# Attention loop: another PSUM plan, the second sequence's products in the context banks, the output projections in a bank of their own

## The chip, the cores and the metric

One NeuronCore of one Trainium2 chip runs the whole program. The metric is the device time of one execution in microseconds; three runs of the kernel before gave 1144.57, 1145.09 and 1146.99 us, median 1145.09. Five engines work side by side, each through its own list of instructions in order: TensorE (PE), VectorE (DVE), ScalarE (ACT), GpSimd (POOL) and SyncE (SP), which issues most DMAs. They meet only at semaphores.

## The reference

Eight sequences of 512 tokens, width 128. Three blocks follow one another: a token block (embedding, attention with softmax, feed-forward), four layers of causal linear attention with feed-forward, and a mixture of eight experts. The change lies in the linear attention. Cut to what matters, one layer of it is:

```
h = layer_norm(x); q, k, v = split(h @ wq), split(h @ wk), split(h @ wv)     # 8 heads of 16
q = softmax(q) / 4;  k = exp(k)
context = cumsum over buckets of 64 tokens of (k^T v), shifted by one bucket
ksum    = cumsum over buckets of sum(k), shifted by one bucket
D   = ksum . q;      att = (q @ context) / max(D, 0.001)
x   = x + att @ wo + bo
x   = x + gelu(layer_norm(x) @ w1 + b1) @ w2 + b2
```

## The kernel before, in words

Sequences go in pairs: four pairs, and in each pair sequence `s` = 0 and 1. In an attention layer a prologue does queries, keys, values and contexts of pair 0; then a loop, written out for each engine (`with pe.Fori(1, PAIRS) as pair`, and the same on `dve`, `act` and `pool`), makes three passes. A pass does the front of pair p (norm transposes, queries, keys/values, contexts, query transposes) and the back of pair p-1 (products, attended transposes, output projection, residual, statistics). After it the back of pair 3 is done, in with the start of the layer's feed-forward. The order within a pass is written by hand for each engine; nothing plans it at run time.

The steps, by name. On PE: `later_norm` transposes the normalised tiles; `queries`, `keys_values`, `contexts` (64-row products of exponentiated keys with values, one for each bucket), `query_transposes`, `products` (L1409; queries by summed contexts, 16 matmuls of 144 columns in the trace), `attended_transposes`, `output` (L1423). All transposes are recorded at line 263. On DVE: `attended` (L866, starts with the copy at L871, ends with the multiplications at L877) divides the products by the denominators; `queries` (L847; maximum at L851, subtraction at L852) prepares the softmax; `attn_residual` calls `residual` (L812, addition at L815), which adds the output projection to x; `masked` (L856; L860, L863) masks the contexts by head; `x_stats` (bn_stats at L618 to the variance at L630) is the statistics for the next norm. On ACT: `exp_queries` (L1157), `keys_values` (L1151 and L1152, twice), `transposed` (L1161, copies out of a transpose bank), `affine` (L1065), `prepare_next` (L1081). On POOL: `contexts` (L458, the running sum over buckets, six additions), `back_rstd` (L319 to L321), `attn_front` (L330, adds `bo` to x), and ahead of the loop a split of the weights (L358, L361).

PSUM has eight banks. Before, 0 and 1 (`TB`) hold the transposes and also the output projections of their sequence; 2 and 7 (`QB`) the queries; 3 and 4 (`KVB`) keys and values of either sequence, and the products of either sequence; 5, 6 and 7 (`GB`) the contexts. After the loop the last products go to banks 3, 4 and 5, 6 (`LAST_OB`). Who may write a bank again is told by semaphores: `t_free[s]` counts residuals, `att_ready[s]` the attended tiles, `cm_ready[s]` the masked contexts, `ctx_ready[s]` POOL's sums, `qs_ready[s]` the queries read out, `v_ready[s]` the keys and values read out.

## Time and profile before

| | |
|---|---|
| median of three runs | 1145.09 us (1144.57 to 1146.99) |
| the profiled execution | 1147.19 us, its span 1145.4 us |
| PE, DVE, ACT, POOL busy | 1051.7, 871.3, 722.7, 657.4 us |
| mean granted PE clock | 0.987 of full speed |

The span is from the first to the last instruction that the profiler saw; times in rows are counted from its start. Busy is the time in which an engine had an instruction at work. PE's instructions overlap and their ends are modelled, so its busy time is no measure of its peak. In a timeline row the figures are the start, the length, the engine, the line, the operation, the tile written and those read, and the count of merged instructions; in square brackets stands how long the engine was idle before it and which instruction ended that.

### The profile page before, as it was taken

Reading aid. Unit: us, or ns where it says so; the run is one execution under the profiler, and the core shown is the slowest. Engines: PE = TensorE matmul, PEld = TensorE weight load, DVE = VectorE, ACT = ScalarE, POOL = GpSimd, SP = SyncE. Lnnn points to the kernel's source line nnn. Section 1 sums busy time; section 2 is a strip of 40 time slices with the busy share of each in tenths; the row PEclk is TensorE's granted clock in tenths of the full one; section 3 lists DMA queues with packets and bytes.
Section 4 is the critical chain, followed back from the end, with each engine's and each line's share of the span. In section 5 each row is a group of like instructions: output and inputs, shape, how many; then the busy total and the mean of one; then the engine's idle time right before and its main releaser. Section 6 shows DMA issues by size and latency. Waiting matters only on the chain.

```text
span 1145.4 us, 19566 instructions
## 1 busy us (share of the span) xinstructions
PE 1051.7 (92%) x5408; PEld 751.3 (66%) x5408; DVE 871.3 (76%) x2428; ACT 722.7 (63%) x1280; POOL 657.4 (57%) x961
## 2 busy tenths in 40 slices
PE   5998888698998899898998989899999999999998
PEld 3766655576667766776667756576767666676765
DVE  2777888888766886588757773488888888888886
ACT  2333555465565545655565645588888788888886
POOL 7633367775318642475318641477776767677755
PEclk9999999799999999999999999999999999999999
DMA  5100000000000010000000000000000000000000
GB/s 169 36 0 0 0 1 19 1 0 12 26 19 1 0 38 0 20 0 12 25 19 1 0 1 0 1 1 10 1 9 0 9 0 9 6 3 9 0 10 9
DMA packets 9329, 13.74 MB, mean 12 GB/s; under 512 B 1344, under 2 KB 6848, under 8 KB 9152
## 3 DMA queue, kind: packets, MB, share of 16 engines
q1 hardware_dynamic: 8256, 11.08, 3.2%
q0 software_dynamic: 1024, 2.10, 0.7%
q8 instruction: 19, 0.31, 0.1%
q14 instruction: 30, 0.25, 0.1%
HBM read 11.08 MB, written 2.10 MB: 12 GB/s over the span
## 4 chain that ended last, share of the span: by engine, by line
PE 66%; DVE 15%; issue 9%; POOL 6%; ACT 2%; DVEq 0%; DMA 0%; POOLq 0%; ACTq 0%
PE ps L1552 12%; PE ps L1335 7%; PE ps L263 5%; PE ps L1515 5%; PE ps L1516 5%; PE ps L1517 5%; PE ps L1426 3%; PE ps L1385 2%; PE ps L1305 2%; PE ps L1306 2%; PE ps L1307 2%; PE ps L1531 2%; PE ps L1530 2%; PE ps L1532 2%; DVE st L618 2%
## 5 line engine op out<-in xcount | busy, mean ns | idle before, releaser
L1222 ACT ACTIVATE ps<-ps,c_moe 128x512 f32<-128x512 f32 x256 | 169.1, 661 | 61.5 <-DVE hT L998 59.9
L998 DVE TENSOR_TENSOR hT<-ps,rb 128x512 f32<-128x512 f32 x256 | 175.3, 685 | 38.2 <-PE ps L1517 32.6
L1223 ACT ACTIVATE pr<-hT,c_moe 128x512 f32<-128x512 f32 x256 | 182.8, 714 | 0.0
L1335 PE MATMUL ps<-g,w_f 128*128 128x512 f32 x320 | 164.3, 595 | 0.0
L1515 PE MATMUL ps<-x_hi,w_up_hi 128*128 (+1 forms) x256 | 157.8, 616 | 1.6 <-issue 1.6
L1107 ACT ACTIVATE g<-ps,w_f 128x512 f32<-128x512 f32 x160 | 108.2, 689 | 61.6 <-PE ps L1307 61.3
L319 POOL TENSOR_TENSOR st_ve<-st_var,eps_t 128x4 f32<-128x4 f32 x80 | 16.7, 209 | 196.8 <-DVE st_var L630 196.8
L458 POOL TENSOR_TENSOR cm<-cm 128x136 f32<-128x136 f32 x192 | 91.0, 474 | 64.9 <-DVE cm L863 51.4
L1305 PE MATMUL ps<-x_hi,w_hi 128*128 128x512 f32 x160 | 101.7, 636 | 12.6 <-DVE x_lo L649 12.6
L1516 PE MATMUL ps<-x_lo,w_up_hi 128*128 (+1 forms) x256 | 100.7, 393 | 0.0
L1517 PE MATMUL ps<-x_hi,w_up_lo 128*128 (+1 forms) x256 | 100.7, 393 | 0.0
L1017 DVE TENSOR_TENSOR kT<-ps,pr 128x512 f32<-128x512 f32 x128 | 87.8, 686 | 8.8 <-ACT pr L1223 6.9
L1017 DVE TENSOR_TENSOR qT<-ps,pr 128x512 f32<-128x512 f32 x128 | 87.7, 685 | 8.8 <-ACT pr L1223 7.2
L568 POOL TENSOR_TENSOR hid_hi<-kT,one_t 128x512 fp32r<-128x512 f32 x56 | 58.3, 1041 | 62.4 <-DVE kT L1017 62.4
L815 DVE TENSOR_TENSOR x<-ps,x 128x512 f32 (+1 forms) x64 | 44.0, 688 | 62.8 <-PE ps L263 51.1
L1552 PE MATMUL ps<-qT,w_down 128*128 128x512 f32 x176 | 90.0, 593 | 0.1
L1552 PE MATMUL ps<-kT,w_down 128*128 128x512 f32 x144 | 74.3, 597 | 1.9 <-ACT yT L1216 1.0
L571 POOL TENSOR_TENSOR hid_lo<-kT,hid_hi 128x512 fp32r<-128x512 f32 x56 | 73.0, 1304 | 4.4
L1515 PEld LDWEIGHTS ps<-x_hi,w_up_hi 128*128 128x128 f32 x256 | 48.4, 189 | 38.9 <-issue 34.5
L1065 ACT ACTIVATE hT<-ps,w_f 128x512 f32<-128x512 f32 x40 | 31.0, 778 | 66.2 <-PE ps L263 66.1
L263 PEld LDWEIGHTS ps<-con,n 128*128 128x128 f32 x352 | 43.0, 145 | 45.4 <-issue 41.3
L1516 PEld LDWEIGHTS ps<-x_lo,w_up_hi 128*128 128x128 f32 x256 | 48.4, 189 | 36.5 <-issue 32.6
(164 smaller groups left out, 2619.7 us busy)
## 6 DMA issues: line engine op xcount, KB each, us to landing
w_f<-ffn_w SPq DMA_DIRECT2D x5, 515.5 KB, 3.3
w_up<-moe_up SPq DMA_DIRECT2D x4, 512.0 KB, 3.6
out<-h_tok SPq DMA_DIRECT2D x8, 256.0 KB, 2.3
w_down<-moe_down SPq DMA_DIRECT2D x1, 1280.0 KB, 10.3
w_la<-attn_w SPq DMA_DIRECT2D x4, 257.0 KB, 2.7
w_dn<-moe_dn SPq DMA_DIRECT2D x4, 192.0 KB, 4.1
x<-emb,idx POOLq DMA_INDIRECT x32, 2.6
pos_sb<-pos SPq DMA_DIRECT2D x1, 256.0 KB, 2.9
```

The costliest lines, as they stand in the source:

```text
L263: last = pe.transpose(bank(dst)[:, t * P:(t + 1) * P], src_tile(t), ident)
L998: dve.tensor_tensor(z2[u % 2][:, :], bank(MZB[u % 4]), rb[:, turn(b)], ALU.mult).then_inc(mz2_ready, 1)
L1017: dve.tensor_tensor(hid[u % 4][:, :], bank(MZB[u % 4]), g2[u % 2][:, :], ALU.add).then_inc(mh_ready, 1)
L1107: act.activation(g[u % 4][:, :], bank(ZB[u % 4]), ACT.Gelu, bias=w_f[:, c:c + 1]).then_inc(g_ready, 1)
L1222: act.activation(bank(MZB[u % 4]), bank(MZB[u % 4]), ACT.Gelu, bias=b1)
L1223: act.activation(g2[u % 2][:, :], z2[u % 2][:, :], ACT.Gelu, bias=b1).then_inc(mg_ready, 1)
L1305: pe.matmul(dst, w1_hi[:, w], h_hi[s], start=True, stop=False)
L1335: ins = pe.matmul(bank(YB[s]), w_f[:, FF + j * P:FF + (j + 1) * P], g[u % 4][:, :], start=(j == 0), stop=(j == J - 1))
L1515: pe.matmul(dst, w_up_hi[:, w], x1_hi[:, turn(b)], start=True, stop=False)
L1516: pe.matmul(dst, w_up_hi[:, w], x1_lo[:, turn(b)], start=False, stop=False)
L1517: pe.matmul(dst, w_up_lo[:, w], x1_hi[:, turn(b)], start=False, stop=True).then_inc(mz_ps, 1)
L1552: ins = pe.matmul(bank(MYB), w_down[:, w:w + P], hid[u % 4][:, :], start=(u == 0), stop=(u == E * J - 1))
```

## The change

The first sequence's products stay in banks 3 and 4, the second's go to 5 and 6, in the loop and after it (`OB`); each tile's 144 columns now begin at column 0 or 256 of a bank. Output projections in the loop go to bank 2 (`WOB`), those after the loop stay in the transpose banks. PE's order in a pass becomes: products 1 behind the queries, attended transposes 0, keys/values 0, output 0, contexts 0, keys/values 1, attended transposes 1, query transposes 0, contexts 1, output 1, query transposes 1. Waits follow the banks: `queries` for sequence 0 wait for the residual of sequence 1 a pass earlier, `contexts` for sequence 0 wait for `att_ready[1]`, `output` of sequence 1 waits for `t_free[0]`, in the loop `query_transposes` no longer wait for `t_free`, and the next norm's transposes after the loop (bank 2) wait for `t_free[1]`. DVE's order in a pass ends residual 0, masked 0, statistics 0, masked 1, residual 1, statistics 1. ACT does both query exponentials ahead of keys/values 0. POOL does both context sums ahead of both `back_rstd`. The two multiplications of `attended` become one. The core of the diff:

```diff
--- before.py
+++ after.py
@@ -188,7 +188,7 @@
         TB = [0, 1]
         UB = [[2, 3, 4], [5, 6, 7]]
         QB, KVB, GB = [2, 7], [3, 4], [5, 6, 7]
-        LAST_OB = [3, 5]
+        OB, WOB = [3, 5], 2
         FIRST_NB = [2, 7]
         ZB, YB = [2, 3, 4, 5], [6, 7]
         MZB, MTB, MYB, GTB, GLB = [0, 1, 2, 3], 4, 5, 6, 7
@@ -494,6 +494,7 @@
                     front, back = steps(pair, "la_front"), steps(pair - 1, "la_back")
                     for s in range(2):
                         contexts(pair, front, s)
+                    for s in range(2):
                         back_rstd(pair - 1, back, s)
                     front.close()
                     back.close()
@@ -809,10 +810,10 @@
                 tok_ff(pair)
             tok_ff(PAIRS - 1, last=True)
 
-            def residual(stp, s, pair):
+            def residual(stp, s, pair, src):
 
                 xs_ = x[:, tiles(pair, s), :]
-                stp.done(dve.tensor_tensor(xs_, bank(TB[s]).rearrange("p (t q) -> p t q", t=T), xs_, ALU.add))
+                stp.done(dve.tensor_tensor(xs_, bank(src).rearrange("p (t q) -> p t q", t=T), xs_, ALU.add))
                 dve.memset(mark[s][:, :], 0.0).then_inc(t_free[s], 1)
 
             def x_stats(stp, s, pair, k):
@@ -863,27 +864,25 @@
                     dve.tensor_tensor(cm[s][:, NB - 2, 0:CW], bank(GB[2])[:, 0:CW], head_mask,
                                       ALU.mult).then_inc(cm_ready[s], 1)
 
-                def attended(pair, stp, s, at=KVB[0]):
+                def attended(pair, stp, s):
 
                     dve.wait_ge(o_ps[s], layer * PAIRS + pair + 1)
-                    o = ps[:, at:at + 2, 0:2 * OW].rearrange("p b (t c) -> p b t c", c=OW)
-                    by_head = "p (b t h) -> p b t h"
-                    stp.done(dve.tensor_copy(qeps[s][:, :].rearrange(by_head, b=2, t=2), o[:, :, :, CW:OW]))
-                    stp.done(dve.tensor_tensor(den[s][:, :].rearrange(by_head, b=2, t=2), o[:, :, :, P:CW],
-                                               qeps[s][:, :].rearrange(by_head, b=2, t=2), ALU.max))
+                    o = ps[:, OB[s]:OB[s] + 2, :].rearrange("p b (t c) -> p (b t) c", t=2)
+                    by_head = "p (t h) -> p t h"
+                    stp.done(dve.tensor_copy(qeps[s][:, :].rearrange(by_head, t=T), o[:, :, CW:OW]))
+                    stp.done(dve.tensor_tensor(den[s][:, :].rearrange(by_head, t=T), o[:, :, P:CW],
+                                               qeps[s][:, :].rearrange(by_head, t=T), ALU.max))
                     stp.done(dve.reciprocal(rden[s][:, :], den[s][:, :]))
-                    for i in range(2):
-                        r = rden[s][:, 2 * i * HEADS:2 * (i + 1) * HEADS].rearrange("p (t h) -> p t h", h=HEADS)
-                        ins = dve.tensor_tensor(att[s][:, 2 * i:2 * i + 2, :].rearrange("p t (h d) -> p t h d", d=DH),
-                                                o[:, i, :, 0:P].rearrange("p t (h d) -> p t h d", d=DH),
-                                                r.unsqueeze(3).broadcast_to([P, 2, HEADS, DH]), ALU.mult)
-                    ins.then_inc(att_ready[s], 1)
-
-                def attn_residual(pair, stp, s):
+                    dve.tensor_tensor(att[s][:, :, :].rearrange("p t (h d) -> p t h d", d=DH),
+                                      o[:, :, 0:P].rearrange("p t (h d) -> p t h d", d=DH),
+                                      rden[s][:, :].rearrange(by_head, t=T).unsqueeze(3).broadcast_to(
+                                          [P, T, HEADS, DH]), ALU.mult).then_inc(att_ready[s], 1)
+
+                def attn_residual(pair, stp, s, src):
                     a = layer * PAIRS + pair
                     dve.wait_ge(wo_ps[s], a + 1)
                     dve.wait_ge(bo_added[s], a + 1)
-                    residual(stp, s, pair)
+                    residual(stp, s, pair, src)
 
                 def k_of(pair):
                     return layer * (2 * PAIRS) + pair + PAIRS
@@ -897,7 +896,7 @@
 
                 def ff_sum(stp, layer, pair, s):
                     dve.wait_ge(yT_ps[s], layer * PAIRS + pair + (PAIRS + 1))
-                    residual(stp, s, pair)
+                    residual(stp, s, pair, TB[s])
 
                 def ff_stats(stp, layer, pair, s):
                     x_stats(stp, s, pair, layer * (2 * PAIRS) + pair + 2 * PAIRS)
@@ -946,18 +945,20 @@
                     queries(pair, front, 0)
                     queries(pair, front, 1)
                     attended(pair - 1, back, 1)
-                    for s in range(2):
-                        attn_residual(pair - 1, back, s)
-                        masked(pair, s)
-                        x_stats(back, s, pair - 1, k_of(pair - 1))
+                    attn_residual(pair - 1, back, 0, WOB)
+                    masked(pair, 0)
+                    x_stats(back, 0, pair - 1, k_of(pair - 1))
+                    masked(pair, 1)
+                    attn_residual(pair - 1, back, 1, WOB)
+                    x_stats(back, 1, pair - 1, k_of(pair - 1))
                     front.close()
                     back.close()
                 stp = steps(PAIRS - 1, "la_back")
                 for s in range(2):
-                    attended(PAIRS - 1, stp, s, LAST_OB[s])
+                    attended(PAIRS - 1, stp, s)
                     ff_split(0, s)
                 for s in range(2):
-                    attn_residual(PAIRS - 1, stp, s)
+                    attn_residual(PAIRS - 1, stp, s, TB[s])
                     x_stats(stp, s, PAIRS - 1, k_of(PAIRS - 1))
                 stp.close()
 
@@ -1169,14 +1170,14 @@
                 with act.Fori(1, PAIRS) as pair:
                     for s in range(2):
                         affine(w_la, 4 * P, k_of(pair), s, TB[s])
+                    exp_queries(pair, 0)
                     transposed(pair - 1, 0, aT_ps, aT, aT_ready)
-                    exp_queries(pair, 0)
+                    exp_queries(pair, 1)
                     keys_values(pair, 0)
-                    exp_queries(pair, 1)
                     prepare_next(pair, 0)
+                    keys_values(pair, 1)
+                    transposed(pair - 1, 1, aT_ps, aT, aT_ready)
                     transposed(pair, 0, qT_ps, qT, qT_ready)
-                    transposed(pair - 1, 1, aT_ps, aT, aT_ready)
-                    keys_values(pair, 1)
                     prepare_next(pair, 1)
                     transposed(pair, 1, qT_ps, qT, qT_ready)
                 act.wait_ge(d_f, layer * 16 + 32)
@@ -1372,6 +1373,8 @@
 
                 def queries(pair, s, later):
                     pe.wait_ge(hT_ready[s], k_of(pair) + 1)
+                    if s == 0 and later:
+                        pe.wait_ge(t_free[1], k_of(pair))
                     if s == 1 and later:
                         pe.wait_ge(cm_ready[1], layer * PAIRS + pair)
                     for t in range(T):
@@ -1387,11 +1390,13 @@
                         if t % 2:
                             ins.then_inc(kv_ps[s], 1)
 
-                def contexts(pair, s):
+                def contexts(pair, s, later=False):
 
                     pe.wait_ge(v_ready[s], layer * PAIRS + pair + 1)
                     if s == 0:
                         pe.wait_ge(qs_ready[1], layer * PAIRS + pair + 1)
+                        if later:
+                            pe.wait_ge(att_ready[1], layer * PAIRS + pair)
                     else:
                         pe.wait_ge(cm_ready[0], layer * PAIRS + pair + 1)
                     for u in range(NB - 1):
@@ -1403,27 +1408,27 @@
 
                 def query_transposes(pair, s):
                     pe.wait_ge(eq_ready[s], layer * PAIRS + pair + 1)
-                    pe.wait_ge(t_free[s], k_of(pair) + 1)
                     transposes(pe, TB[s], lambda t: eq[s][:, t * P:(t + 1) * P]).then_inc(qT_ps[s], 1)
 
-                def products(pair, s, at=KVB[0]):
+                def products(pair, s):
 
                     pe.wait_ge(qT_ready[s], layer * PAIRS + pair + 1)
                     pe.wait_ge(ctx_ready[s], layer * PAIRS + pair + 1)
                     for u in range(NB):
                         t, r = u // 2, BUCKET * (u % 2)
                         ctx_u = zero_ctx[:, :] if u == 0 else cm[s][:, u - 1, :]
-                        ins = pe.matmul(bank(at + t // 2)[r:r + BUCKET, (t % 2) * OW:(t % 2 + 1) * OW],
+                        c = (t % 2) * 2 * P
+                        ins = pe.matmul(bank(OB[s] + t // 2)[r:r + BUCKET, c:c + OW],
                                         qT[s][:, u * BUCKET:(u + 1) * BUCKET], ctx_u, start=True, stop=True)
                     ins.then_inc(o_ps[s], 1)
 
                 def attended_transposes(s):
                     transposes(pe, TB[s], lambda t: att[s][:, t, :]).then_inc(aT_ps[s], 1)
 
-                def output(pair, s):
+                def output(pair, s, dst):
                     pe.wait_ge(aT_ready[s], layer * PAIRS + pair + 1)
                     for t in range(T):
-                        ins = pe.matmul(bank(TB[s])[:, t * P:(t + 1) * P], aT[s][:, t * P:(t + 1) * P],
+                        ins = pe.matmul(bank(dst)[:, t * P:(t + 1) * P], aT[s][:, t * P:(t + 1) * P],
                                         w_la[:, 3 * P:4 * P], start=True, stop=True)
                     ins.then_inc(wo_ps[s], 1)
 
@@ -1443,6 +1448,7 @@
                 keys_values(1)
                 for s in range(2):
                     contexts(0, s)
+                    pe.wait_ge(t_free[s], k_of(0) + 1)
                     query_transposes(0, s)
                 with pe.Fori(1, PAIRS) as pair:
                     a = layer * PAIRS + pair
@@ -1451,29 +1457,30 @@
                     later_norm(pair, 1)
                     queries(pair, 0, True)
                     queries(pair, 1, True)
+                    products(pair - 1, 1)
                     pe.wait_ge(att_ready[0], a)
                     attended_transposes(0)
                     keys_values(0)
-                    pe.wait_ge(v_ready[0], a + 1)
-                    products(pair - 1, 1)
-                    output(pair - 1, 0)
-                    contexts(pair, 0)
+                    pe.wait_ge(qs_ready[0], a + 1)
+                    output(pair - 1, 0, WOB)
+                    contexts(pair, 0, True)
+                    keys_values(1)
+                    attended_transposes(1)
                     query_transposes(pair, 0)
-                    pe.wait_ge(att_ready[1], a)
-                    attended_transposes(1)
-                    keys_values(1)
-                    output(pair - 1, 1)
                     contexts(pair, 1)
+                    pe.wait_ge(t_free[0], k_of(pair) + 1)
+                    output(pair - 1, 1, WOB)
                     query_transposes(pair, 1)
 
                 k, f = layer * (2 * PAIRS) + 2 * PAIRS, layer * PAIRS + PAIRS
                 pe.wait_ge(n_ready[0], k + 1)
+                pe.wait_ge(t_free[1], k)
                 transposes(pe, FIRST_NB[0], lambda t: n[0][:, t, :]).then_inc(nT_ps[0], 1)
                 pe.wait_ge(n_ready[1], k + 1)
                 pe.wait_ge(cm_ready[1], layer * PAIRS + PAIRS)
                 transposes(pe, FIRST_NB[1], lambda t: n[1][:, t, :]).then_inc(nT_ps[1], 1)
                 for s in range(2):
-                    products(PAIRS - 1, s, LAST_OB[s])
+                    products(PAIRS - 1, s)
                 for s in range(2):
                     pe.wait_ge(att_ready[s], layer * PAIRS + PAIRS)
                     attended_transposes(s)
@@ -1481,7 +1488,7 @@
                 pe.wait_ge(w1_split, layer + 2)
                 for s in range(2):
                     ff_up(f, s)
-                    output(PAIRS - 1, s)
+                    output(PAIRS - 1, s, TB[s])
 
                 def ff(pair, **which):
                     feed_forward(layer * (2 * PAIRS) + pair + 2 * PAIRS, layer * PAIRS + pair + PAIRS, **which)
```

## Rows read from the trace of the kernel before

**Rows 1.** The page, first part: busy us, share of the span, instructions.

```profile
PE 1051.7 (92%) x5408; PEld 751.3 (66%) x5408; DVE 871.3 (76%) x2428; ACT 722.7 (63%) x1280; POOL 657.4 (57%) x961
```

**Rows 2.** Busy time by stretch: one loop pass; the start of the third layer.

```profile
core 0: us, PE busy (x) PEld busy (x) DVE busy (x) ACT busy (x) POOL busy (x), PEclk, DMA share, GB/s
365.93:382.91 16.98, 15.36 (x132) 13.03 (x132) 13.54 (x47) 10.39 (x24) 10.94 (x21) 1.00 0.00 0
472.00:478.00 6.00, 4.87 (x34) 4.04 (x34) 2.87 (x10) 3.49 (x9) 3.71 (x8) 0.72 0.00 0
```

**Rows 3.** Timeline of one pass, second layer, all engines.

```profile
365.93 0.19 DVE L871 COPY qeps<-ps 128x32 f32<-128x32 f32 x1 [0.17 <-issue]
...
366.77 0.75 DVE L877 TENSOR_TENSOR nrm<-ps,rden 128x256 f32<-128x256 f32 x2
...
367.44 0.68 DVE L851 TENSOR_REDUCE qmax<-ps 128x32 f32<-128x512 f32 x1
...
368.88 0.63 ACT L1157 ACTIVATE pr<-pr 128x512 f32<-128x512 f32 x1
369.42 0.37 ACT L1151 ACTIVATE yT<-ps 128x256 f32<-128x256 f32 x1
369.48 0.69 DVE L852 TENSOR_TENSOR pr<-ps,qmax 128x512 f32<-128x512 f32 x1
...
370.28 0.38 ACT L1152 ACTIVATE v<-ps 128x256 f32<-128x256 f32 x1
...
370.71 0.34 PE L1416 MATMUL ps<-zero_ctx,qT 128*64 128x144 f32 x1 [0.75 <-ACT v L1152]
...
371.96 0.19 DVE L871 COPY qeps<-ps 128x32 f32<-128x32 f32 x1 [1.79 <-PE ps L1416]
...
372.93 1.19 PE L1400 MATMUL ps<-v,yT 64*128 64x136 f32 x14
373.47 0.68 DVE L815 TENSOR_TENSOR x<-ps,x 128x512 f32 x1
374.19 0.58 DVE L860 TENSOR_TENSOR cm<-ps,con 128x408 f32<-128x408 f32 x1
...
374.42 0.63 PE L263 MATMUL ps<-con,pr 128*128 128x128 f32 x4 [0.30 <-DVE mark L816]
...
375.32 1.89 PE L1385 MATMUL ps<-w_la,hT 128*128 128x256 f32 x8
375.39 0.29 DVE L618 BATCH_NORM_STATS2 st<-x 128x6 f32 x1
...
377.25 0.45 DVE L630 SCALAR_TENSOR_TENSOR st_var<-st_m,st_dd 128x4 f32<-128x4 f32 x1
...
378.26 0.69 DVE L815 TENSOR_TENSOR x<-ps,x 128x512 f32 x1 [0.56 <-PE ps L1426]
...
379.26 1.07 DVE L860 TENSOR_TENSOR cm<-ps,con 128x408 f32<-128x408 f32 x2 [0.18 <-PE ps L1400]
```

**Rows 4.** VectorE's timeline, second layer: the other starts of `attended` for sequence 0.

```profile
347.98 0.19 DVE L871 COPY qeps<-ps 128x32 f32<-128x32 f32 x1 [2.08 <-PE ps L1416]
...
382.91 0.19 DVE L871 COPY qeps<-ps 128x32 f32<-128x32 f32 x1
...
399.68 0.18 DVE L871 COPY qeps<-ps 128x32 f32<-128x32 f32 x1
```

**Rows 5.** GpSimd's timeline, first pass of the second layer.

```profile
348.08 3.23 POOL L458 TENSOR_TENSOR cm<-cm 128x136 f32<-128x136 f32 x6
...
356.23 2.51 POOL L330 TENSOR_TENSOR x<-x,bo 128x512 f32 x2
358.68 3.25 POOL L458 TENSOR_TENSOR cm<-cm 128x136 f32<-128x136 f32 x6
```

**Rows 6.** TensorE's timeline, end of the second layer's loop.

```profile
397.67 0.63 PE L263 MATMUL ps<-con,n 128*128 128x128 f32 x4 [0.40 <-DVE cm L863]
```

**Rows 7.** TensorE's timeline, start of the third layer.

```profile
473.89 1.98 PE L1400 MATMUL ps<-v,yT 64*128 64x136 f32 x14 [1.13 <-DVE cm L863]
```

## The prediction

> **What bounds the kernel now.** I read the page first, then the busy time by stretch, then the chain of waits and the timeline of one pass of the attention loop. The page has TensorE (PE) busy for 1051.7 us and VectorE (DVE) for 871.3 us of 1145.4 [rows 1]; that average says little, because the diff touches only the attention loop, which makes three passes in each of four layers. One pass of 16.98 us holds 15.36 us of PE, 13.54 of DVE, 10.39 of ScalarE (ACT) and 10.94 of GpSimd (POOL), at the full granted clock [rows 2]. So no engine is full, and the pass is set by a loop of waits. The reader is to follow it in [rows 3], all of it in the second layer. I count from A0, the start of `attended` for sequence 0 (365.93), and write A1, R, M, S for `attended` of sequence 1, the residual, the masking and the statistics.
>
> A0 takes 1.51 us, the queries of sequence 0 start at 367.44 and those of sequence 1 end at 369.48 + 0.69 = 370.17. ACT turns keys and values of sequence 0 over from 369.42 to 370.66, and only then does PE start the second sequence's products (370.71, after 0.75 idle behind that ACT step). DVE has waited 1.79 us for them when A1 starts at 371.96. Output projection 0 and contexts 0 follow the products on PE (2.22 us from the products' start to the start of contexts 0, which then take 1.19). R0 is at 373.47, M0 at 374.19. PE waits 0.30 for R0 to free the transpose bank, S0 starts at 375.39, R1 has 0.56 us of idle before it (output projection 1), M1 0.18 (contexts 1), and after S1 the next A0 starts at 382.91 [rows 3, 4]. The three periods of this layer are 365.93 - 347.98 = 17.95, then 16.98, then 399.68 - 382.91 = 16.77, together 51.70 us [rows 3, 4].
>
> **The change part by part.** *Products of sequence 1 into the context banks.* They no longer share the two key/value banks with the first sequence's, so on PE they go right behind the queries, ahead of keys/values and no longer behind v of sequence 0. The same PE work, moved: DVE's wait of 1.79 us before A1 goes, and A1 follows the queries directly. What is late next: the masking of sequence 0, because contexts 0 still need v.
>
> *ACT's order.* Both query exponentials now stand ahead of keys/values. That is a cost: v of sequence 0, ready 4.73 us after A0 now (370.66), waits for the second one. Queries end 1.51 + (370.17 - 367.44 = 2.73) = 4.24 after A0, less 0.06 for `attended` (below): 4.18. An exponential holds ACT for 0.54 us (368.88 to 369.42), the key/value step takes 1.24: v at 4.18 + 0.04 + 0.54 + 1.24 = 6.0 after A0, 1.3 later than now [rows 3]. But nothing but contexts 0 is left behind it: 0.05 + 1.19 + 0.05 and M0 starts at 7.3, against 374.19 - 365.93 = 8.26 now. A1 and R0 lie before that in DVE's queue and end at 4.12 + 1.51 + 0.72 = 6.35, so DVE idles about 0.95 there.
>
> *DVE's order M0, S0, M1, R1, S1.* From M0 to S0 1.20, S0 to its last operation's end 377.70 - 375.39 = 2.31: M1 could start at 10.85. It needs contexts 1: PE from contexts 0 (start 6.05) takes about 1.14, keys/values 1 for 1.73 (1.89 with its drain), two sets of transposes of 0.45 each (374.42 to 375.32 for two), so 9.85; v of sequence 1 is then ready (the last half of the keys/values drains at 9.1, ACT needs two steps of 0.3 to 0.38 behind it, 9.8). Contexts 1 end 1.2 later and M1 starts at 11.1. R1 follows at 12.3 (its output projection, about 1.0 behind contexts 1, ends at 12.1: just in time), 0.72 later S1, 2.45 to the next A0 (now 3.65 from M1's start, 379.26 to 382.91, of which 1.20 is masking). Sum: 7.3 + 1.2 + 2.31 + 0.25 + 1.2 + 0.72 + 2.45 = 15.45. So a pass of 15.5 instead of 16.98, a gain of 1.5 [rows 3, 4].
>
> *Output projections in bank 2.* The transpose banks need no wait for R any more: the 0.30 of PE idle goes. Instead output 1 waits for R0 (done at 6.4, wanted at 11), and the next queries 0 wait for R1 (done 2.4 before the next A0, wanted about 0.6 before it): covered by 4 and 1.8 us; were the cover gone, each us would be a us on PE's queue.
>
> *`attended` in one multiplication.* Two of 128x256, 0.75 together, become one of 128x512; the queries' subtraction of that size, also from PSUM, takes 0.69 [rows 3]. Between 0.37 lost and 0.37 saved (a half of the 0.75) I take the 0.06 of the nearest row.
>
> *POOL's order.* Both context sums go ahead of both rstd steps. Sums 1 start with M1's end (12.4), take 3.23 [rows 5] and end 0.2 after the next A0; PE comes to products 1 about 1.2 after that A0: contexts 1 leave its queue at 11.0, then output 1, query and norm transposes, products 0, norm transposes and two queries, each of an output's size (1.0 + 0.45 + 0.45 + 1.13 + 0.45 + 2.1), make 16.6. The rstd of sequence 0 comes 3 us later; its next reader is the following pass's statistics, over 6 us away. No DMA and no instruction of the SP queue moves.
>
> *First pass of a layer.* Here the cover is gone. The prologue is unchanged, so A0 is too. POOL starts the sums of sequence 1 at 348.08 and ends them at 351.31, 3.33 after A0 [rows 4, 5]. Products 1, now at the head of PE's work, wait for that; behind them queue attended transposes 0, keys/values 0, output 0 and contexts 0: 3.37 + 1.13 + 0.45 + 1.73 + 1.1 puts contexts 0 at 7.75, M0 at 8.95, M1 at 12.75, the next A0 at 17.1. Gain 17.95 - 17.1 = 0.8. POOL's bias and weight-split steps before sums 0 of this pass (358.68, [rows 5]) are 10.7 after A0; the sums end at 361.9, before PE needs them near 362.5.
>
> *End of the loop.* The next norm's transposes go to bank 2, so they wait for R1. It ends 13.1 after A0; two transposes of about 0.5 (0.56 from 397.67 to the products, [rows 6]) and products 0 of 1.2 give 15.45, so the last A0 comes at 15.45, not at the 15.25 that DVE alone would allow (the last pass has no way back: 16.77 against 16.98). Gain 1.3. A1 behind it still stands behind the split that precedes it.
>
> Sum for a layer: 0.8 + 1.5 + 1.3 = 3.6. The other layers run the same loop (12 passes in all), and I take them alike: 14 us. Feed-forward and expert phases keep their length and start earlier. The profiled execution took 1147.19 us, its span 1145.4 and 1.79 around it; 14 us less is 1133.2. It lay 2.1 above the median of the runs, 1145.09, so the median I forecast is 1131.
>
> **The rivals.** *B, half the gain.* PE, 15.36 busy in 16.98, is pressed into 15.5 with almost nothing spare. If transposes, loop return and the tight places above (contexts 1, output 1) each slip by a few tenths, a pass is 16.2 and the first gains nothing: 0 + 0.8 + 0.6 a layer, 5.6 in all, 1139.5. For it: four waits that come within 0.3 us of each other. Against: each is a single slip, not a chain.
>
> *C, slower: products 1 wait for POOL in every pass.* What the first pass shows becomes the rule. It decides once sums 1 end later than about 1.2 after A0; PE's whole queue stands behind. Were POOL to reach them only after an rstd step, as now (about 1.0: half of what its 10.94 leaves over 2 x 3.23 and 2.51, [rows 2, 5]), and the bias additions (2.51), they would end at 0.2 + 3.5 = 3.7, 0.4 later than in the first pass, and a pass would take 17.5: 12 x 17.5 = 210 against 4 x 51.7 = 206.8, 1148. Against: sums 1 stand directly behind sums 0, which end 0.5 before M1 does.
>
> *D, slower: the clock.* From 472 to 478 us, at the start of the third layer, the granted clock was 0.72, that is the lower level (1.2 GHz) for part of it [rows 2], and the contexts took 1.98 us instead of 1.19 [rows 3, 7]. PE had stood idle ahead of it. If one such stretch of contexts and two sets of transposes (0.8 + 2 x 0.45) fell into each pass, that would be 12 x 1.7 = 20 us against 14 gained: 1151. The loop runs at 1.00 with its idle of 0.75 and 0.30, and the change leaves fewer gaps, save in the first pass. The Trainium skill, TensorE: Matmul & The Clock Gate, section "A second HAM failure mode: psum-queue depth-cycling", speaks against the change here: work that goes round through PSUM banks each pass can let PE idle so often that its clock swings between the levels. By that rule case D would hold; the trace so far disagrees with it inside the loop.
>
> *E, more.* PE becomes the only bound: 15.36 in all twelve passes against a mean of 17.23, 22.4 us, 1122.7. For it: the chain above has only 0.1 over PE's busy time. Against: the first pass's wait is certain.
>
> *F, no change.* The late v costs what the early products give, the change does nothing in the end: 1145.
>
> **How the numbers follow.** Forecast 0.62, B 0.15, E 0.09, C 0.05, F 0.05, D 0.04. A measurement of this kernel can tell 0.2% (2.3 us) from no change. Faster is forecast, B and E, 0.86; within, F, 0.05; slower, C and D, 0.09. The forecast's own range is 1127 to 1136 (0.3 us on each of twelve passes, and one stretch of low clock more or less at a layer's start, 1.7). The range for 8 in 10 reaches to B's and E's places: 1123 to 1141.
>
> **What would show it.** Right: 15.5 from A0 to A0 in the second pass; no DVE wait before A1; a DVE wait near 1 us before M0, ended by contexts 0; PE's products 1 directly behind the queries, waiting about 1 us for POOL in the first pass only; v of sequence 0 6.0 after A0. Wrong: products 1 waiting for POOL in every pass, M1 or R1 waiting over 0.5 us for PE, the last A0 waiting for R1's release by over 0.5, or a lower granted clock inside the loops.

## The result, and the profile after

The changed kernel takes 1136.55 us (median of four runs, 1135.45 to 1137.61), the kernel before 1145.18 beside it: a ratio of 0.9913, 95% interval 0.9898 to 0.9928. A later series gave 1135.59 against 1146.64, 0.9902 (0.9884 to 0.9920). It is faster, by 8.6 to 11 us, and lies inside the range of 1123 to 1141; the forecast was 1131, and the time lies 0.55 us beyond the forecast's own range, which ended at 1136.

The first part of the page after, to hold against [rows 1], with busy time, share of the span and instructions:

```profile
span 1135.7 us, 19550 instructions
PE 1053.1 (93%) x5408; PEld 756.9 (67%) x5408; DVE 869.2 (77%) x2396; ACT 720.4 (63%) x1280; POOL 656.1 (58%) x961
```

Hardly any work went away: DVE has 32 instructions fewer (the halved multiplication, 4 x 4 x 2), and PE is busy 1.4 us longer. The gain is idle time. Busy time by stretch after, the same pass of the second layer as in [rows 2]:

```profile
365.30:380.66 15.36, 15.13 (x134) 13.21 (x133) 13.24 (x44) 10.18 (x25) 10.91 (x21) 1.00 0.00 0
```

Now 15.36 us hold 15.13 of PE: 1.62 of idle before, 0.23 after. The timeline of that pass, all engines, answers [rows 3]; A0 is the first line and the last is the next A0:

```profile
365.30 0.19 DVE L872 COPY qeps<-ps 128x32 f32<-128x32 f32 x1 [0.16 <-issue]
...
366.14 0.69 DVE L876 TENSOR_TENSOR nrm<-ps,rden 128x512 f32<-128x512 f32 x1
...
366.65 0.34 PE L1421 MATMUL ps<-zero_ctx,qT 128*64 128x144 f32 x1
...
369.40 0.18 DVE L872 COPY qeps<-ps 128x32 f32<-128x32 f32 x1
...
370.84 0.39 ACT L1153 ACTIVATE v<-ps 128x256 f32<-128x256 f32 x1
...
371.22 0.69 DVE L816 TENSOR_TENSOR x<-ps,x 128x512 f32 x1 [0.30 <-PE ps L1431]
371.29 1.19 PE L1405 MATMUL ps<-v,yT 64*128 64x136 f32 x14 [0.23 <-ACT v L1153]
...
372.51 1.07 DVE L861 TENSOR_TENSOR cm<-ps,con 128x408 f32<-128x408 f32 x2 [0.48 <-PE ps L1405]
...
373.72 0.29 DVE L619 BATCH_NORM_STATS2 st<-x 128x6 f32 x1
...
376.43 1.07 DVE L861 TENSOR_TENSOR cm<-ps,con 128x408 f32<-128x408 f32 x2 [0.42 <-PE ps L1405]
...
377.64 0.69 DVE L816 TENSOR_TENSOR x<-ps,x 128x512 f32 x1
...
377.79 3.25 POOL L458 TENSOR_TENSOR cm<-cm 128x136 f32<-128x136 f32 x6 [0.69 <-DVE cm L864]
...
380.66 0.19 DVE L872 COPY qeps<-ps 128x32 f32<-128x32 f32 x1 [0.15 <-issue]
```

PE takes the products of sequence 1 at 366.65 with no bracket behind them: neither the queries nor POOL hold them up. A1 (369.40) has no wait, where before it had 1.79. VectorE's three remaining waits are 0.30 for output 0, 0.48 for contexts 0 and 0.42 for contexts 1; the 0.23 of PE ahead of contexts 0 is the late v.

The first pass of this layer, a row of TensorE's with its wait, three of VectorE's, and POOL's sums against [rows 5]:

```profile
351.57 0.31 PE L1421 MATMUL ps<-zero_ctx,qT 128*64 128x144 f32 x1 [0.89 <-POOL cm L458]
```

```profile
348.11 0.19 DVE L872 COPY qeps<-ps 128x32 f32<-128x32 f32 x1 [2.06 <-PE ps L1421]
...
352.80 0.19 DVE L872 COPY qeps<-ps 128x32 f32<-128x32 f32 x1 [0.48 <-PE ps L1421]
...
356.14 0.69 DVE L816 TENSOR_TENSOR x<-ps,x 128x512 f32 x1 [1.80 <-PE ps L1431]
```

```profile
348.21 3.21 POOL L458 TENSOR_TENSOR cm<-cm 128x136 f32<-128x136 f32 x6
...
358.80 3.22 POOL L458 TENSOR_TENSOR cm<-cm 128x136 f32<-128x136 f32 x6
```

And the end of the loop, TensorE's rows after, to hold against [rows 6]:

```profile
393.87 1.09 PE L263 MATMUL ps<-con,n 128*128 128x128 f32 x8 [0.59 <-DVE mark L817]
...
396.54 0.31 PE L1421 MATMUL ps<-zero_ctx,qT 128*64 128x144 f32 x1 [0.44 <-POOL cm L458]
```

The next A0 comes at 396.14. So the three passes take 17.19, 15.36 and 15.48 us, where [rows 3, 4] have 17.95, 16.98 and 16.77. I call the stretch from a layer's first A0 to its fourth its loop: 48.56, 48.03, 48.00 and 48.37 us after, 51.47, 51.70, 51.41 and 51.53 before. The four loops shrank by 206.11 - 192.96 = 13.15 us, the span only by 1145.4 - 1135.7 = 9.7. What is outside the loops grew from 939.29 to 942.74. It is the same code in both kernels, but for the last pair's steps behind the fourth A0 (one multiplication for two, the place of the products in PSUM, one wait). These cost nothing: from the fourth A0 of the first layer to the first of the second, at full clock in both, it takes 77.02 us before and 76.94 after.

Where it grew: 3.12 us ahead of the first loop, -1.07 between the loops, 1.40 behind the last. Busy time by stretch, from 12 us to the first A0 (the granted clock is the third figure from the end of a row), before and after:

```profile
12.00:219.49 207.49, 174.65 (x895) 121.62 (x896) 163.22 (x548) 87.81 (x174) 109.51 (x188) 0.95 0.08 25
```

```profile
12.00:222.61 210.61, 178.78 (x893) 124.83 (x894) 162.42 (x548) 88.05 (x174) 109.13 (x189) 0.94 0.08 25
```

The same matmuls take 178.78 us instead of 174.65, at a mean clock lower by 0.01. Windows of 4 us show one of the places: the stretch from 126 to 130 us was granted 0.60 in the kernel after (first row) and 1.00 in the kernel before (second row).

```profile
126.00:130.00 4.00, 3.18 (x8) 2.54 (x9) 3.83 (x20) 1.42 (x3) 0.41 (x2) 0.60 0.00 0
```

```profile
126.00:130.00 4.00, 3.72 (x15) 2.74 (x16) 3.83 (x22) 2.72 (x5) 0.95 (x2) 1.00 0.00 0
```

PE came to both from the same 2.27 us of idle, for VectorE's split of the activations: after it the clock stood at the lower level in one execution, not in the other. The matmul behind that idle starts at 126.28 before and at 126.82 after, so 0.54 of the 3.12 us is there ahead of any low clock that either trace shows.

### The profile page after: what moved, and what is told of

Same layout as the page of the kernel before. It is cut to its first block, busy times and chain, and to the rows that moved or that the text cites. A ratio compares the mean times of both kernels' runs of the same rounds, so it can differ in the third digit from the quotient of the medians.

```text
span 1135.7 us, 19550 instructions
## 1 busy us (share of the span) xinstructions
PE 1053.1 (93%) x5408; PEld 756.9 (67%) x5408; DVE 869.2 (77%) x2396; ACT 720.4 (63%) x1280; POOL 656.1 (58%) x961
## 4 chain that ended last, share of the span: by engine, by line
PE 59%; issue 15%; DVE 12%; POOL 11%; ACT 2%; POOLq 1%; DMA 0%; DVEq 0%; ACTq 0%
PE ps L1559 12%; PE ps L1336 5%; PE ps L1522 5%; PE ps L1523 5%; PE ps L1524 5%; PE ps L263 4%; POOL cm L458 4%; POOL rstd L320 2%; PE ps L1538 2%; PE ps L1388 2%; PE ps L1537 2%; PE ps L1539 2%; PE ps L1306 2%; PE ps L1405 2%; PE ps L1307 2%
## 5 line engine op out<-in xcount | busy, mean ns | idle before, releaser
L319 POOL TENSOR_TENSOR st_ve<-st_var,eps_t 128x4 f32<-128x4 f32 x80 | 17.1, 214 | 197.6 <-DVE st_var L631 197.5
```

## The experiments

One table holds the traces, as the verdicts rest on the same sums: the four loops; what is outside; and, outside, the time at the lower clock (windows of about 4 us, each its length x (1 - granted clock) x 2, as the lower level is half of the upper). The median and the ratio to the kernel before beside it follow. Where a pass is quoted, it is one of the second layer, if nothing else is said.

| kernel | loops | outside | low clock | median | ratio (95%) |
|---|---|---|---|---|---|
| before | 206.11 | 939.29 | 29.7 | 1145.18 | 1 |
| after | 192.96 | 942.74 | 36.2 | 1136.55 | 0.9913 (0.9898-0.9928) |
| before_again | 206.36 | 938.54 | 34.3 | 1146.64 | 1 |
| after_again | 192.45 | 940.65 | 35.9 | 1135.59 | 0.9902 (0.9884-0.9920) |
| before_filled | 205.98 | 940.12 | 15.8 | 1147.72 | 1.0005 (0.9995-1.0014) |
| after_filled | 193.43 | 941.67 | 25.9 | 1136.84 | 0.9909 (0.9892-0.9925) |
| products_late | 223.5 | 941.1 | 39.8 | 1166.3 | 1.0161 (1.0144-1.0178) |
| residual_first | 206.22 | 937.98 | 29.6 | 1147.37 | 1.0005 (0.9995-1.0014) |
| out_in_transpose_banks | 204.06 | 941.14 | 36.7 | 1149.04 | 1.0016 (1.0007-1.0026) |
| products0_first | 192.46 | 938.34 | 28.4 | 1132.7 | 0.9878 (0.9861-0.9894) |
| act_kv_first | 191.82 | 942.88 | 39.4 | 1136.03 | 0.9904 (0.9889-0.9919) |
| pool_prologue | 190.87 | 943.83 | 40.1 | 1134.38 | 0.9888 (0.9873-0.9903) |
| pool_old | 196.67 | 938.03 | 26.1 | 1138.03 | 0.9930 (0.9915-0.9946) |
| better | 187.4 | 941.5 | 41.4 | 1130.29 | 0.9849 (0.9835-0.9862) |

**Does the time outside belong to the change?** Both kernels once more (before_again, after_again, no edit), and both with PE's long idles filled with transposes of the identity whose result nobody reads: 12 ahead of a token feed-forward's first matmul, 48 and 40 ahead of the contexts in the first layer's prologue.

```diff
+                        filler(ZB[u % 4], 12)
                     pe.wait_ge(h_split[s], f + 1)
```

> The kernel before, word for word, for a second trace. Theory 1 (the change saves 13 us in the loops, and about 4 us of it are missing in the total only because of stretches in which TensorE's granted clock is low, outside the loops, and these fall differently from execution to execution): the three passes of a layer again take 51.4 to 51.7 us, but the start of the first layer's loop, 219.5 us in the first trace, is elsewhere by 1 us or more, and so is the count of low-clock stretches between 120 and 220 us. Theory 2 (the change itself costs some 4 us outside the loops): 219.5 again, within 0.5.

> The changed kernel, word for word. Loops again 48.0 to 48.6 us a layer by both theories. Theory 1: the first loop starts at another time than 222.6 us, by 1 us or more. Theory 2: at 222.6 again within 0.5.

> The kernel before, with transposes of the identity that nobody reads, put where TensorE idles: 12 of them ahead of each wait for the split input in the token block's feed-forward, 48 and 40 ahead of the two sequences' contexts at the start of the first attention layer. They should keep the granted clock at its upper level there. Theory 1: the granted clock is 1.00 from 120 to 220 us, the first loop starts 2 to 4 us earlier than 219.5, the whole is 2 to 4 us faster than the kernel before. Theory 2 says nothing of this kernel alone.

> The changed kernel with the same idle transposes at the same places. Theory 1: the first loop starts within 0.7 us of where it does in the kernel before with the same filling, the whole is 4 to 7 us faster than the changed kernel, and 12 to 14 us faster than the filled kernel before (ratio to the kernel before about 0.986). Theory 2: still only 8 to 9.5 us between the two filled kernels.

The loops repeat to 0.5 us; the outside moved by 0.75 (before) and 2.1 us (after) with no edit at all, and the first loop started 1.4 and 2.8 us earlier, as theory 1 wanted. So the loops' gain is the change's (13.15, then 13.91), and the outside wanders. It doesn't wander evenly, though: after is longer there in all three pairs, by 3.45, 2.11 and 1.55 us. The fillers missed their forecasts: before_filled is no faster than before, and 10.9 us lie between the filled kernels, neither 12 to 14 nor 8 to 9.5. They lowered the low-clock time (34.3 to 15.8, 35.9 to 25.9) and saved nothing, and a row of before_filled shows a reason: some of them stand where PE had no idle to fill.

```profile
138.46 1.47 PE L1302 MATMUL ps<-con 128*128 128x128 f32 x12
```

Around these twelve, VectorE's splits lie 6.86 us apart (136.38 to 143.24), without them in before 5.54 (135.87 to 141.41), at full clock in both. Filling therefore doesn't say what a stretch of low clock costs; the unfilled traces bear on it, further down.

**What hangs on the early products?** products_late puts products 1 back behind v of sequence 0, and leaves all else.

```diff
                     queries(pair, 1, True)
-                    products(pair - 1, 1)
...
                     keys_values(0)
+                    pe.wait_ge(v_ready[0], a + 1)
+                    products(pair - 1, 1)
```

> The changed kernel, but the second sequence's products stand on TensorE where they stood before, behind the keys and values of sequence 0 and the wait for v; banks, other orders and the rest as in the change. Theory 1 (the gain of the loops is the products' early place: attended 1 must be done before contexts 0, which take over its banks): v 6.0 us after A0, products to 7.25, attended 1 to 8.8, contexts 0 only then, the masking at 10.1 instead of 7.3: a pass of about 18, a layer's loop near 54 us, slower than the kernel before (51.5). Rival (the early place is worth only its own 1.1 us on TensorE): a pass of 16.5, a layer 49.5.

The second pass of the second layer takes 19.14 us (373.85 to 392.99), and the kernel 1.6% more than the kernel before. The pass's timeline, all engines:

```profile
379.38 0.39 ACT L1153 ACTIVATE v<-ps 128x256 f32<-128x256 f32 x1
...
379.83 0.34 PE L1421 MATMUL ps<-zero_ctx,qT 128*64 128x144 f32 x1 [2.01 <-ACT v L1153]
...
381.18 0.19 DVE L872 COPY qeps<-ps 128x32 f32<-128x32 f32 x1 [3.15 <-PE ps L1421]
...
383.07 1.73 PE L1405 MATMUL ps<-v,yT 64*128 64x136 f32 x14
```

With v later (two exponentials ahead of it on ACT) and PE's products still behind it, PE is idle for 2.01 us and A1 waits 3.15, not 1.79. This is also the only kernel with the lower clock inside its loops (elsewhere under 0.4 us at a loop's edge): 10.1 us of it, in three of the twelve passes. The pass above is one of them, and its contexts take 1.73 instead of 1.19. The same pass of the third layer, at clock 1.00, takes 18.23 us, 1.27 more than the kernel before's 16.96; the other 0.9 of the 19.14 goes with the clock. TensorE's row of that pass in the third layer shows a second cost:

```profile
516.91 1.16 PE L1405 MATMUL ps<-v,yT 64*128 64x136 f32 x14 [0.64 <-DVE nrm L876]
```

The contexts wait 0.64 us for A1 to read the products out of their banks. So without the early products the rest of the change is a loss. How much of it is ACT's order and how much the shared banks was not run apart; act_kv_first, below, shows what ACT's order costs in the changed kernel.

**DVE's order.** residual_first puts R1 back ahead of M1.

```diff
+                    attn_residual(pair - 1, back, 1, WOB)
                     masked(pair, 1)
-                    attn_residual(pair - 1, back, 1, WOB)
```

> The changed kernel, but VectorE does residual 1 ahead of masked 1, as before. Theory 1 (the chain through VectorE sets the pass): residual 1 waits for output 1, which stands behind contexts 1 on TensorE, to 12.1 us after A0 instead of 10.85, the masking behind it: a pass of 16.4 instead of 15.4, a layer 51 instead of 48.0. Rival (TensorE, 15.2 to 15.4 busy in a pass, sets it): VectorE has room, a pass of 15.4 to 15.6, a layer 48 to 48.5.

The loops are at 206.22, and the whole gain is gone. Two rows of the second pass, PE and then DVE:

```profile
367.85 0.31 PE L1421 MATMUL ps<-zero_ctx,qT 128*64 128x144 f32 x1 [0.99 <-POOL cm L458]
...
379.13 0.69 DVE L816 TENSOR_TENSOR x<-ps,x 128x512 f32 x1 [1.62 <-PE ps L1431]
```

R1 waits 1.62 us for output 1, which PE does behind contexts 1, while M1 could have run. And M1 later makes POOL's sums later: products 1 wait 0.99 for them in the second pass too. That is rival C's place; the order M1, R1 is what keeps it away.

**The bank of the output projections.** out_in_transpose_banks writes them to the transpose banks, as before; the query transposes wait for R again.

```diff
-                    output(pair - 1, 1, WOB)
+                    output(pair - 1, 1, TB[1])
...
+                    pe.wait_ge(t_free[s], k_of(pair) + 1)
```

> The changed kernel, but the loop's output projections go to the transpose banks as before, with the query transposes waiting for the residuals again; nothing uses bank 2 besides the queries. Theory 1 (the own bank is needed only because residual 1 now stands late): query transposes 0 wait for nothing, query transposes 1 wait for residual 1, done 13.1 us after A0 and wanted at 12.0: a pass of 16.3 to 16.6, a layer 50.5. Rival (the bank is worth the 0.30 us of idle seen before): a pass of 15.7, a layer 49.

Passes of 16.57 and 16.84, the loops only 2 us under before, and the median even 0.16% above it: its ten executions had 41.5 us of low clock on the mean (span x (1 - granted clock) x 2), before beside them 30.7, and that goes with it. TensorE's row of the second pass, then VectorE's next A0:

```profile
380.75 0.63 PE L263 MATMUL ps<-con,pr 128*128 128x128 f32 x4 [1.12 <-DVE mark L817]
```

```profile
383.17 0.19 DVE L872 COPY qeps<-ps 128x32 f32<-128x32 f32 x1 [0.51 <-PE ps L1420]
```

The transposes' wait of 0.30 in [rows 3], there for R0, is 1.12 for R1 in the new order, which puts R1 behind M1 in DVE's queue. A bank of its own is worth 1.2 us in the second pass and 11.1 us in all loops, though the prediction booked it at 0.30 a pass.

**POOL's order.** pool_old does sums 0, rstd 0, sums 1, rstd 1 again.

```diff
                         contexts(pair, front, s)
-                    for s in range(2):
                         back_rstd(pair - 1, back, s)
```

> The changed kernel, but in the loop GpSimd does sums 0, rstd 0, sums 1, rstd 1, as before. Theory 1: rstd 0 ends about 13.4 us after A0, masked 1 at 12.4, so sums 1 come 1.0 later, 1.2 after the next A0, just when TensorE wants them: a pass longer by 0.0 to 0.3, a layer 48 to 48.9. Rival (GpSimd's order is what lets the early products run): sums 1 a full rstd step late on TensorE's path, a pass longer by 1.0 or more, a layer 51.

The second pass takes 15.77, 0.41 more than after; expected were 0 to 0.3. POOL's and TensorE's rows:

```profile
377.54 3.22 POOL L458 TENSOR_TENSOR cm<-cm 128x136 f32<-128x136 f32 x6
```

```profile
365.67 0.31 PE L1420 MATMUL ps<-zero_ctx,qT 128*64 128x144 f32 x1 [0.35 <-POOL cm L458]
```

Sums 1 start 1.0 us later by the rstd step (13.48 after A0, not 12.49), and products 1 wait 0.35 in the second pass of layers 2 to 4 (1.10 in the first layer): rival C's mechanism at a small price. Undoing this step alone lengthened the loops by 196.67 - 192.96 = 3.7 us.

**Three steps further.** products0_first does the last products of sequence 0 ahead of the next norm's transposes, which wait for R1. act_kv_first does keys/values 0 ahead of the second exponential on ACT, as before the change. pool_prologue does both sums ahead of the rstd steps in a layer's prologue too. better has all three.

```diff
+                products(PAIRS - 1, 0)
                 pe.wait_ge(n_ready[0], k + 1)
                 pe.wait_ge(t_free[1], k)
...
-                for s in range(2):
-                    products(PAIRS - 1, s)
+                products(PAIRS - 1, 1)
```

```diff
+                    keys_values(pair, 0)
                     exp_queries(pair, 1)
-                    keys_values(pair, 0)
```

```diff
                     contexts(0, stp, s)
+                for s in range(2):
                     if first:
                         tower_rstd(tok, PAIRS - 1, s)
```

> The changed kernel, but after the loop the products of sequence 0 stand ahead of the two sets of norm transposes, so they don't wait behind residual 1 (0.6 us of TensorE idle there in the trace). Theory 1 (the last pass ends with this wait): the last pass 15.2 instead of 15.5, a layer's loop 0.3 shorter, 1.2 us in all. Rival (the next step, sums 1 on GpSimd or the split input, takes it back): the last pass 0.3 shorter, but attended 1 as late as before, nothing in all.

> The changed kernel, but ScalarE turns keys and values 0 over ahead of the second query exponential, as before. Theory 1 (VectorE's chain sets the pass, and v is on it): v some 0.4 us earlier, contexts 0 no longer wait for it (0.2 us of TensorE idle there in a pass), a pass of 15.2 instead of 15.36, a layer's loop 47.6 instead of 48.0. Rival (the exponential moved back is itself late for something): query transposes 0 or 1 wait, a pass of 15.4 or more.

> The changed kernel, but at a layer's start GpSimd does the context sums of both sequences ahead of the rstd steps between them, so sums 1 end 1.5 us earlier. Theory 1 (the first pass is long because the products of sequence 1 head TensorE's work and wait 0.9 us for sums 1): no wait there, the first pass of layers 2 to 4 16.3 instead of 17.2 to 17.5, a layer 47.1, 2.5 us in all; layer 1, where TensorE comes later, unchanged. Rival (the first pass is long because GpSimd's queue holds the weight split and the bias ahead of sums 0 of that pass): first pass unchanged within 0.2.

> The changed kernel with three edits together: both context sums ahead of the rstd steps at a layer's start, keys and values 0 ahead of the second exponential on ScalarE, and products 0 ahead of the norm transposes behind the loop. Theory 1: a layer's loop 46.3 to 46.8 us, 186 to 188 in all four instead of 192.5, the time 1129 to 1132 in a series in which the changed kernel takes 1135 to 1137 (ratio to the kernel before 0.984 to 0.988). Rival (TensorE is the bound already): 190 or more in the loops, 1133 or more.

products0_first: the last pass of the second layer takes 15.13, not 15.48, and what follows takes it back nowhere between the loops (76.92, 78.31 and 77.00 us, where after has 76.94, 78.30 and 77.02). Its loops are only 0.5 us shorter than after's, as the first layer's first pass took 17.87, not 17.20; the rest of its lead lies outside. act_kv_first: the second pass takes 15.11, not 15.36, which is what the late v cost. So ACT's new order doesn't pay. The loops of act_kv_first are 0.6 to 1.1 us shorter than after's and its time is the same, as the outside lies at 942.88. pool_prologue was half right: the first pass of layers 2 to 4 takes 16.74 to 17.04 and not 16.3, and that of the first layer, where nothing was expected, fell from 17.20 to 16.39. POOL's rows in the second layer show what is next there:

```profile
355.00 2.50 POOL L330 TENSOR_TENSOR x<-x,bo 128x512 f32 x2
357.46 6.42 POOL L458 TENSOR_TENSOR cm<-cm 128x136 f32<-128x136 f32 x12
```

Sums 0 stand behind the bias and weight-split steps, and now end barely when PE wants them (0.17 of wait at 360.84). With all three the loops take 187.4 us, and 1130.29 us is the fastest time of this study; its interval of 0.9835 to 0.9862 lies below both of the changed kernel's. A pass of better, by stretch:

```profile
362.39:377.50 15.11, 14.83 (x132) 13.10 (x132) 13.24 (x45) 9.99 (x24) 10.92 (x21) 1.00 0.00 0
```

## Why the prediction came out as it did

**The chain of the pass held.** In us after A0, forecast and measured (365.30 taken off the rows):

| | forecast | measured |
|---|---|---|
| v of sequence 0 | 6.0 | 5.93 |
| contexts 0 start | 6.05 | 5.99 |
| M0 | 7.3 | 7.21 |
| S0 | 8.5 | 8.42 |
| M1 | 11.1 | 11.13 |
| R1 | 12.3 | 12.34 |
| next A0 | 15.45 | 15.36 |
| the first pass | 17.1 | 17.19 |
| the last pass | 15.45 | 15.48 |

The single multiplication took the 0.69 of its neighbour. PE waited 0.89 us for POOL in the first pass (about 1 was forecast), and the last pass was held by R1's release as worked out (0.59 us of wait, with A0 late by 0.28). One wait lay elsewhere: the 0.95 before M0 came as 0.30 before R0, for output 0, and 0.48 before M0. The sum had R0 directly behind A1, with no term for output 0, which stands behind keys/values 0 on PE and ends 5.75 us after A0 (371.05). It changed nothing, as M0 was set by contexts 0 all the same.

**The layers were not quite alike.** The second layer gained 51.70 - 48.03 = 3.67 (3.6 was forecast), the others 2.91, 3.41 and 3.16; the first layer's first pass gained only 0.19. There products 0 wait for POOL's sums 0, which the prediction, taking the layers alike, had ending before PE needs them:

```profile
237.84 0.31 PE L1421 MATMUL ps<-zero_ctx,qT 128*64 128x144 f32 x1 [1.17 <-POOL cm L458]
```

Loops: 13.15 us against 14.

**The step that failed is "Feed-forward and expert phases keep their length".** Of the profiled execution's 1137.52 us, 4.3 above the 1133.2 of the sum, 3.45 are outside the loops and 0.85 in them. Of the 3.45 only 0.33 (1.40 - 1.07) is in the phases that the step names; 3.12 is ahead of the first loop, which the sum held fixed without naming it. The length outside isn't fixed even for one kernel, and goes with the low clock: over the twelve traces without fillers it runs from 937.98 to 943.83 us with 26.1 to 41.4 us at the lower level, correlation 0.84, and a straight line through them rises by 0.33 us for each us of low clock. The 6.5 us more of it in after than in before are worth 2.2 us by that line, an estimate; 1.3 stay as scatter (the points lie 1.1 us about the line). The other executions have a time and a mean granted clock on record, and they don't agree on the price: within a kernel, over 94 executions without fillers, a us of low clock goes with 0.14 us of time, and from kernel to kernel, by medians and mean clocks, a us outside the loops with 0.44. So 1 to 3 of the 3.45 us go with the low clock. The clearest pair is the code between the first and the second layer's loop, by stretch, after and then act_kv_first:

```profile
271.17:348.11 76.94, 71.68 (x353) 49.12 (x354) 51.72 (x197) 43.37 (x73) 27.33 (x49) 1.00 0.07 21
```

```profile
268.54:347.06 78.52, 73.27 (x353) 50.49 (x354) 51.70 (x196) 43.52 (x73) 27.31 (x49) 0.98 0.07 21
```

Same counts of PE and its loads, 1.59 us more of PE, 1.58 longer, with 3.4 us of low clock in it. As much of it ahead of the third layer's loop in out_in_transpose_banks cost 0.4 (78.68 us from loop to loop, 78.30 in after, where PE waits 1.11 us for POOL at that place and the slower work has cover). So it counts where it falls. The forecast's own range had room for one such stretch, and its bounds were too narrow for several. The remaining 1.2 us to the median of 1136.55 are the second slip: the sum was moved from the profiled execution to the median by 2.2 us, because before's had lain that far (2.1) above; after's lay 0.97 above its median. That distance belonged to one execution.

What stays open is why the low clock lay longer in after than in before. It is hardly the chance of two traces: the mean granted clock is 0.985 to 0.989 in the 41 later executions of the kernel before and 0.979 to 0.986 in the eight of after, six of which lie below all of the 41. In the traces the surplus is ahead of the first loop (27.3 us there against 20.5, in the second pair 23.9 against 20.5), where both kernels do the same work in the same order. Over all kernels there are 26 to 41 us with no order by the loops' length (residual_first 29.6, pool_old 26.1, better 41.4). How the edit bears on the clock there, no run shows.

**The rivals.** B (half the gain) has the time nearest to the result: its 1139.5 is 3.0 us off, the forecast's 1131 is 5.5. It doesn't have the cause: the second layer's passes gained the 3.67 that was worked out, where B has 1.4, and most of what is missing lies outside the loops. That the time fell inside the range owes something to the range's reaching to B. C showed where one part is undone (0.35 and 0.99 us of wait) and not in the change. D fell for the change: the granted clock is 1.00 in all its loops. The Trainium skill's rule in TensorE: Matmul & The Clock Gate, section "A second HAM failure mode: psum-queue depth-cycling", which spoke for D, does not agree with those traces; only products_late, with 2.01 us of idle in a pass, had the lower clock there. E (PE the only bound) has the second pass's 15.36 to the hundredth by luck: PE was busy for 15.13 of it, better's passes go on to 15.11 and 14.87, and the first pass isn't E's at all. F fell: the late v takes back 0.25 us a pass, not the gain.

## What to carry to other kernels

In a loop of several in-order engines work the new order through as one chain from a fixed event to the same event a pass later, with every wait as a candidate; single savings don't add up: with bank, DVE order or POOL order undone alone the loops lose 11, 13 and 3.7 of their 13 us, and the bank's own wait had been 0.30 a pass. Then look at the clock of the phases that don't change, over more than one execution, before giving their length as fixed, and don't carry one execution's distance from the median over to the next kernel.

## What the runs showed of the hardware

The same single idle of PE was followed by the lower clock in one execution and by the full one in another: 2.27 us before the window at 126 us above, and 1.13 us ahead of the third layer's contexts. Before, that is [rows 7], with 1.98 us for the contexts; after, TensorE's row is

```profile
469.91 1.16 PE L1405 MATMUL ps<-v,yT 64*128 64x136 f32 x14 [1.13 <-DVE cm L864]
```

A us of low clock goes with 0.14 to 0.44 us of time, by three lines through different sets of executions, where half would be lost if PE alone set the time; two stretches of 3.4 us cost 1.6 and 0.4. Taking low clock away with idle work (18.5 and 10 us less of it) gained nothing, as that work took time of its own.
